# Outer taps of a depthwise convolution: from VectorE tensor products to ScalarE per-channel products, in three of four attention blocks

### What was edited?

In blocks 1 to 3 the two outer-tap products leave VectorE. ScalarE does them instead, as 16 activations per block: one channel (128 x 128 elements) each, out = Identity(scale x v), the scale being that channel's tap from the constants in memory. Two such activations stand at the head of `late_step(t)`, in steps 18 to 25 (block 1), 30 to 37 (block 2) and 58 to 65 (block 3). They are written to the k and v areas of a block that is finished: block 0's for blocks 1 and 2, block 1's for block 3. VectorE adds straight from there. Two semaphores are new: lepe_ok (both sides of each block written) and lepe_used (VectorE's last addition of a block done). Block 0 stays as it was. A block now has 39 operations, and the quota after step 32 is 1.8 per step instead of 1.9; EXP_AT comes out at the same steps.

```diff
-WINDOW_OPS = (41, 41, 41, 41)
+WINDOW_OPS = (41, 39, 39, 39)
+LEPE_FROM = {1: 18, 2: 30, 3: 58}
+LEPE_AT = {first + n // 2: tuple((b, m // HD, m % HD) for m in (n, n + 1)) for b, first in LEPE_FROM.items() for n in range(0, 2 * HD, 2)}
+
+LEPE_HOME = {1: 0, 2: 0, 3: 1}
-    return min(sum(WINDOW_OPS) - AHEAD, 7 * min(t, SENT_BY) // 4 + (19 * max(t - SENT_BY, 0) + 9) // 10)
+    return min(sum(WINDOW_OPS) - AHEAD, 7 * min(t, SENT_BY) // 4 + (18 * max(t - SENT_BY, 0) + 9) // 10)
+        def lepe(b, side):
+
+            o = LEPE_HOME[b] * COMBO + (side + 1) * HD * P
+            return qkv[:, o:o + HD * P]
+            def lepe_products(t):
+                for b, side, d in LEPE_AT.get(t, ()):
+                    if (side, d) == (0, 0):
+
+                        act.wait_ge(att_ok, LEPE_HOME[b] + 1)
+                        if b == 1:
+
+                            act.wait_ge(qkv_ok, EARLY_JOBS)
+                        else:
+
+                            act.wait_ge(lepe_used, b - 1)
+                            act.wait_ge(qkv_odd, EARLY_JOBS // 4)
+                    tap = R_CW + (b % 2 * 3 + 2 * side) * HD + d
+                    v0 = b * COMBO + 2 * HD * P + d * P
+                    last_product = nc.scalar.activation(lepe(b, side)[:, d * P:(d + 1) * P], qkv[:, v0:v0 + P], ACT.Identity,
+                                                        scale=row[:, tap:tap + 1])
+                    if d == HD - 1:
+                        last_product.then_inc(lepe_ok, 1)
             def late_step(t):
+                lepe_products(t)
-                    for t, (o, i) in ((0, (slice(1, 8), slice(0, 7))), (2, (slice(0, 7), slice(1, 8)))):
-                        tt(p2, v2, taps[:, t].unsqueeze(2).to_broadcast([P, HD, P]), ALU.mult)
+                    for side, (o, i) in enumerate(((slice(1, 8), slice(0, 7)), (slice(0, 7), slice(1, 8)))):
+                        if b == 0:
+                            tt(p2, v2, taps[:, 2 * side].unsqueeze(2).to_broadcast([P, HD, P]), ALU.mult)
+                            yield
+                            tt(q3[:, :, :, o], q3[:, :, :, o], p3[:, :, :, i], ALU.add)
+                        else:
+                            dve.wait_ge(lepe_ok, 2 * (b - 1) + side + 1)
+                            outer = lepe(b, side).rearrange("p (d w t) -> p d w t", d=HD, t=WIN)
+                            settle()
+                            sum_up = nc.vector.tensor_tensor(q3[:, :, :, o], q3[:, :, :, o], outer[:, :, :, i], ALU.add)
+                            if side:
+                                sum_up.then_inc(lepe_used, 1)
+                            else:
+                                do(sum_up)
                         yield
-                        tt(q3[:, :, :, o], q3[:, :, :, o], p3[:, :, :, i], ALU.add)
-                        yield
+                    if b:
+                        dve.wait_ge(lepe_used, b)
```

More of the change, by code:

```diff
@@ L338, in build @@
         var_ok, dev_ok = sem("var_ok"), sem("dev_ok")
+        lepe_ok, lepe_used = sem("lepe_ok"), sem("lepe_used")
         row = cst[:, C_ROW:CONSTS]
```

### What does the profiler show before the change?

How to read it: one execution, slowest core, us unless ns; L and a number is a source line. 1 busy time by engine, 2 the same in 40 slices (tenths; PEclk the granted TensorE clock), 3 DMA queues, 4 the chain that set the end, 5 groups by cost and what they waited for, 6 DMA issues and landing times.

```text
span 445.9 us, 7300 instructions
## 1 busy us (share of the span) xinstructions
PE 397.9 (89%) x1989; PEld 307.6 (69%) x1989; DVE 362.4 (81%) x593; ACT 224.3 (50%) x616; POOL 230.4 (52%) x221
## 2 busy tenths in 40 slices
PE   7798899999999999999998999989989999999200
PEld 6687699899667777677776777767667777676200
DVE  3879952986999999999999999999986355489951
ACT  3744334227464544744677665665447644655100
POOL 3531176776687777860000000017887777777671
PEclk9998899999999999999999999999999999999855
DMA  7998522228466666677532333336657996665752
GB/s 176 345 410 359 200 93 97 87 90 265 152 189 195 199 206 209 194 233 202 176 112 84 107 104 108 112 96 194 183 168 205 285 243 186 177 193 156 208 150 80
DMA packets 55878, 80.55 MB, mean 181 GB/s; under 512 B 8480, under 2 KB 47264, under 8 KB 55584
## 3 DMA queue, kind: packets, MB, share of 16 engines
q1 hardware_dynamic: 42912, 50.91, 37.1%
q0 software_dynamic: 9216, 25.96, 19.2%
q10 hardware_dynamic: 3712, 3.21, 2.5%
HBM read 43.48 MB, written 36.57 MB: 180 GB/s over the span
## 4 chain that ended last, share of the span: by engine, by line
PE 58%; DVE 24%; issue 8%; DMA 2%; ACT 2%; SPq 2%; ACTq 1%; POOL 1%; DVEq 1%; POOLq 0%
PE gate L992 19%; PE ps_y L1015 13%; DVE prod L1095 4%; DVE sc L1095 4%; PE ps_y L1008 4%; PE ps_y L943 4%; PE up L982 3%; DVE qkv L1095 3%; DVE inter_s L1533 3%; PE up L921 3%; PE gate L921 2%; PE misc L883 2%; PE misc L1042 2%; DVE yacc L1615 2%; SPq L442 2%
## 5 line engine op out<-in xcount | busy, mean ns | idle before, releaser
L992 PE MATMUL gate<-wrec,xgT 128*128 x444 | 151.1, 463 | 3.0 <-ACT xgT L726 2.5
L595 POOL DMA_INDIRECT xs_dram<-xrow,slot_i x96 | 107.3, 1118 | 43.9 <-issue 20.2
L615 POOL DMA_INDIRECT gat<-y_dram,slot_i x50 | 54.4, 1088 | 116.4 <-DMA y_dram<-y_s 101.8
L1015 PE MATMUL ps_y<-wrec,interT 88*128 x444 | 114.2, 380 | 0.0
L992 PEld LDWEIGHTS gate<-wrec,xgT 128*128 128x128 f32 x444 | 75.6, 190 | 28.9 <-issue 5.0
L1015 PEld LDWEIGHTS ps_y<-wrec,interT 88*128 88x128 f32 x444 | 75.4, 190 | 6.4 <-issue 0.3
L734 ACT ACTIVATE gate_s<-gate 128x176 f32<-128x176 f32 x111 | 35.3, 318 | 70.3 <-PE ps_y L1008 68.0
L1533 DVE SCALAR_TENSOR_TENSOR inter_s<-gate,xg,gate_s 128x176 f32<-128x176 f32 x111 | 43.7, 394 | 30.8 <-ACT gate_s L734 30.3
L754 ACT ACTIVATE y_s<-ps_y 128x256 f32<-128x256 f32 x107 | 41.1, 384 | 50.4 <-PE up L982 47.8
L1008 PEld LDWEIGHTS ps_y<-ident,inter_s 128*88 128x88 f32 x222 | 26.6, 123 | 37.9 <-issue 19.2
L1008 PE MATMUL ps_y<-ident,inter_s 128*88 128x128 f32 x222 | 42.4, 273 | 5.4 <-DVE y_s L1557 3.2
(11 more groups left out here) (215 smaller groups left out, 627.3 us busy)
## 6 DMA issues: line engine op xcount, KB each, us to landing
xg<-xs_dram SPq DMA_DIRECT2D x111, 136.0 KB, 2.6
y_dram<-y_s SPq DMA_DIRECT2D x111, 128.0 KB, 2.1
wrec<-wexp SPq DMA_DIRECT2D x14, 608.0 KB, 15.1
xs_dram<-zrow SPq DMA_DIRECT2D x1, 2176.0 KB, 12.0
xn_dram<-xrow SPq DMA_DIRECT2D x8, 256.0 KB, 3.5
qkv<-xn_dram SPq DMA_DIRECT2D x8, 256.0 KB
xs_dram<-xrow,slot_i POOLq DMA_INDIRECT x96, 2.8
wrec<-wexp SPq DMA_DIRECT2D x1, 1216.0 KB, 5.8
```

The source lines that it names most:

```text
L595: nc.gpsimd.indirect_dma_start(xs_dram[0:DONE[max(d for d in DONE if d <= c)] * P, :], bass.IndirectOffsetOnAxis(slot_i[:, o:o + 1], 0), x ...
L615: nc.gpsimd.indirect_dma_start(places[place_of(n)][:, there:there + H], None, y_dram[0:DONE[max(d for d in DONE if d <= first)] * P, :], b ...
L992: last = nc.tensor.matmul(guA[t % 2][:, 0:2 * I], xgT[:, t % 2, k * P:(k + 1) * P], wrec[:, bass.ds(record + k * 2 * I, 2 * I)], start=(k ...
L1015: last = nc.tensor.matmul(ps_y[:, t % 2 * 2 * H:t % 2 * 2 * H + H], interT[:, t % 2, k * P:(k + 1) * P], wrec[0:HALF, bass.ds(record + KT ...
```

### How fast was the old version?

| | us |
|---|---|
| median of three runs | 449.63 |
| profiled execution | 447.64 |
| its span | 445.9 |
| TensorE busy (share) | 397.9 (89%) |
| VectorE busy | 362.4 (81%) |
| ScalarE busy | 224.3 (50%) |
| GpSimd busy | 230.4 (52%) |

### What was expected?

TensorE and VectorE are both full, with 8.0 us of TensorE stalls recoverable. Gains reach 0.67 us at step 50, 1.03 by step 53 and 2.1 at step 83, so 449.63 becomes 447.5; range 444.9 to 450.2.

### What happened to the run time?

The edit saved 0.58% of the run time.

The changed kernel takes 447.24 us (median of 22 runs) against 449.44 for the kernel before (22 runs). The ratio is 0.9942, 95% interval 0.9924 to 0.9959: 2.6 us less, between 1.8 and 3.4. Forecast were 2.1 less. In a later series (12 runs) the same changed kernel came out at 0.9979 (0.9943 to 1.0016): 0.9 us less, between 2.6 less and 0.7 more, which alone can't be told from no change. The two intervals overlap.

What follows compares the result with a forecast made beforehand.

Steps and rivals of the forecast that it cites:

- steps 28 to 50: Expert loop: TensorE's stalls fall from 1.69 to 1.02 us, gain 0.67; 0.14 of them is ScalarE late in step 42.
- 50 to 53: Block 2's row sum waits for its exponential in step 50; of 2.0 us 1.0 is left, gain so far 1.03.
- Which engine sets the pace: Expert loop: TensorE and VectorE both full; 8.0 us of TensorE stalls are all a lighter VectorE can give back.
- D(t) = M(t-2) + 2.15: TensorE's down matmuls of step t, D(t), start no earlier than 2.15 us after VectorE's gate product M(t-2).
- ScalarE at 0: Steps 18-25, 30-37, 58-65: products of 0.40 us, 0.70 a pair, fit ScalarE's idle time and cost 0.
- The slower rival: ScalarE becomes the bound in the 24 product steps; at 0.72 us spacing per product 451.4 us; chance 0.11.
- Steps 53 to 83: No stalls to step 72, M(72) 1.32 earlier; then VectorE sets the pace, 26.47 us against 27.24; gain 2.1.
- From D(50) to D(83): Expert loop, steps 50 to 83: the gain grows from 0.67 us at D(50) to 2.1 at D(83).
- The tail: GpSimd's gathers start 1.9 us earlier; its last wait for a stored tile, 1.04 us, covers the difference of 0.2.
- The rival "all 6.8 us": VectorE bounds throughout, all removed time comes off: 442.8, or 445.0 if two removals give nothing; chance 0.12.

Runs made afterwards that it cites:

- experiments 1 and 4: 1: the change's ScalarE products alone, VectorE's work as before, ratio 0.9998 to before; 4: changed kernel with pace back at 1.9, ratio 0.9969 to before.
- Experiment 6: Changed kernel with one attention operation moved from step 80 to step 56; ratio 0.9952 to the kernel before.

### Why was the prediction right?

The mechanism is borne out from step to step, with two terms off that nearly cancel (steps 28 to 50 and 50 to 53), and there is luck in how close the total came: two executions of the changed kernel have shifts of 2.28 and 1.13 us at step 83, around a forecast of 2.1. The profiled execution took 446.97 and not the forecast 445.5, since its loop began 1.5 us later than that of before.

- **Which engine sets the pace.** Right. The products only: 0; the removal only: the whole effect from step 43 to 83. The rule D(t) = M(t-2) + 2.15 reads in the changed kernel as M(81) = 325.79 and D(83) = 327.92, a distance of 2.13:

```profile
325.79 0.40 DVE L1575 SCALAR_TENSOR_TENSOR inter_s<-gate,xg,gate_s 128x176 f32<-128x176 f32 x1
```

- **ScalarE at 0.** Right, and the duration too (401 ns against 0.40). Its room was undersized (1.34 us; an isolated burst has 2.0). The slower rival needed 0.72 of spacing per product; a pair of 0.69 us with 0.40 for each puts it at 0.29.
- **Steps 28 to 50, 0.67 us.** The step of the prediction with the poorest footing. Measured, beyond the shift at step 28, were 0.87 us gained in one execution and 0.24 lost in the other. The forecast had no term for SyncE's wait for the scatter, and gave the wait for the attention copy 0.14 (step 42); that was 0 in one execution and 0.44 in the other. Nor was all time over 2.49 before VectorE's, as I had it: in step 40 of before M(38) + 2.15 explains 0.3 us less than the trace has. VectorE's part was rightly seen: with pace 1.9 it holds each of steps 36 to 43 (experiments 1 and 4), with the single operation of step 36 it stops there. The 0.32 from step 43 to 50 is the same in all four executions.
- **Steps 50 to 53.** The mechanism right: the row sum waits for the exponential, the copy comes late, of 2.0 us at D(51) (forecast 1.99 from the earlier trace rows) 1.16 are left at D(52). From D(50) to D(53) 0.21 us were gained, forecast 0.36.
- **Steps 53 to 83.** M(72) 1.44 earlier, forecast 1.32, with ScalarE's gate ahead of it as forecast; VectorE's time from M(72) to M(81) 26.42, forecast 26.47, before 27.24. M(72), behind a wait for ScalarE's gate:

```profile
299.37 0.40 DVE L1575 SCALAR_TENSOR_TENSOR inter_s<-gate,xg,gate_s 128x176 f32<-128x176 f32 x1 [0.37 <-ACT gate_s L744]
```

- **From D(50) to D(83)** that makes 1.35 to 1.38 in four executions; forecast 2.1 - 0.67 = 1.43.
- **The tail.** Right in the result: the distance from D(110) to the end stays 35.1. But the first gather started 1.1 and not 1.9 us earlier in the loop's time, and the last 2.3 earlier, so 1.2 us and not 0.2 had to be absorbed. The wait of 1.04 alone did not hold that: some 0.30 us stand before every gather, and it shrank to 0.31. Another wait stood right behind it, 1.32 before the 86th gather (first row, of before), which is 0.31 in the changed kernel; together they had 1.8 us of room, which I had not counted. The second row is the gather after the last wait for a store, now:

```profile
421.52 2.54 POOL L615 DMA_INDIRECT spare<-y_dram,slot_i  x1 [1.32 <-DVE yacc L1615]
```

```profile
417.50 1.92 POOL L625 DMA_INDIRECT gat<-y_dram,slot_i  x1 [0.31 <-DMA y_dram<-y_s]
```

- **The rival "all 6.8 us".** Fell: the removals of steps 56 and 66 gave nothing, as argued (the shift is -1.14 from step 53 to step 71). Experiment 6 shows the other side: an operation put into step 56 is free (the shift stays at -1.15 to step 71), the one taken out of step 80 is worth 1.33.

### What carries over to other kernels?

Where two engines are both near full, write down for each step how far the second is behind the first and from which lag it stops it; an operation is worth its duration only before such a point and nothing in front of a gap. Then look at where the order puts the operations before taking any away: here, in the kernel with six removed, moving four gave 4.2 us more from step 43 to 83, where the removal had given 1.7. Moving alone, without the removal, ended slower, so reckon to the end of the chain and not to the last moved operation. And compare stages from a common start: the 2.8 us by which executions differ before the loop, and 1.1 us in one stretch of it, are as large as the effect.

### What was not expected of the hardware?

A load queue that waits once for another engine's scatter makes a stretch of seven steps differ by 1.1 us between executions of the same kernel, while the steps from 4 to 28 and from 43 to 83 agree within 0.05 us. And a ScalarE that is full for one step costs TensorE 0.40 us for 2.43 us of added work.
